# Loading each slice of mixing weights with two DMAs of 4 KB rows instead of one with 8 KB rows

## The edit

`Weights.load` issues two DMAs for a slice. Each moves half of the modes for all 128 partitions: 512 KB in rows of 4 KB. Both raise the semaphore of the slot by 16, and `arrived` waits for both halves. Slots, order and the times at which loads are issued are the same.

```diff
 class Weights:
 
+    PARTS = 2
...
     def load(self, eng, r):
         s = r % self.SLOTS
-        eng.dma_start(self.slots[s], self.dram[r]).then_inc(self.loaded[s], 16)
+        for part in range(self.PARTS):
+            at = slice(part * MODES * C // self.PARTS, (part + 1) * MODES * C // self.PARTS)
+            eng.dma_start(self.slots[s][:, at], self.dram[r][:, at]).then_inc(self.loaded[s], 16)
 
     def arrived(self, eng, r):
-        eng.wait_ge(self.loaded[r % self.SLOTS], 16 * (r // self.SLOTS + 1))
+        eng.wait_ge(self.loaded[r % self.SLOTS], 16 * self.PARTS * (r // self.SLOTS + 1))
```

## The computation

```python
def _L0_conv_ref(X, W_res, b_res, fw0, fw1):
    res = X @ W_res + b_res
    X_ft = jnp.fft.rfft2(Xc, s=(r, r), norm='ortho')
    top = jnp.einsum('bixy,ioxy->boxy', X_ft[:, :, :modes, :modes], w0)
    bot = jnp.einsum('bixy,ioxy->boxy', X_ft[:, :, r - modes:, :modes], w1)
    ...
    return jax.nn.silu(Xo + res)          # Xo: the inverse transform of top and bot

def _L1_conv_ref(X, kernel_re, kernel_im):
    Xf = jnp.fft.rfftn(X, axes=(-3, -2), norm='forward')
    Yf = Yf.at[:, :M0F, :M1].set(jnp.einsum('xyij,bxyj->bxyi', kernel[:M0F, :M1], Xf[:, :M0F, :M1]))
    Yf = Yf.at[:, -M0B:, :M1].set(jnp.einsum('xyij,bxyj->bxyi', kernel[-M0B:, :M1], Xf[:, -M0B:, :M1]))
    return jnp.fft.irfftn(Yf, axes=(-3, -2), s=(s1, s2), norm='forward')

x = x + _L0_conv_ref(_gn(x), ...)
x = x + _L1_conv_ref(_gn(x), ...)
```

## The kernel as it stood

| | before |
|---|---|
| time, median of 3 runs | 367.31 us |
| the profiled execution's own time | 369.19 us |
| its span on the slowest core | 367.4 us (cores: 360.6 to 367.4) |
| busy PE / DVE / ACT / POOL | 81% / 51% / 49% / 17% of the span |
| chain that ended last | PE 58%, DMA 13%, DVE 11%, issue 7%, SPq 6% |
| DMA | 86.45 MB in 17,773 packets, mean 235 GB/s |
| loads of weight slices | 33 of 1024 KB, on SyncE's queue |

### Profiler output for the unedited kernel

The page is one execution under the profiler, slowest core; times in us unless marked ns, Lnnn a source line. Parts: engine busy times, 40 slices in busy tenths (PEclk is TensorE's granted clock), DMA queues, the critical chain, the costliest instruction groups (busy, mean ns, idle before and its releaser), DMA issues.

```text
span 367.4 us, 7185 instructions; the slowest of 8 cores (360.6 to 367.4 us)
## 1 busy us (share of the span) xinstructions
PE 296.8 (81%) x2884; PEld 209.0 (57%) x2884; DVE 189.1 (51%) x420; ACT 178.7 (49%) x335; POOL 62.0 (17%) x91
## 2 busy tenths in 40 slices
PE   0768788879557799999979999999986866878790
PEld 0223223258456799999857677733465755656550
DVE  0223343254320874767653565587463322699992
ACT  1457677062110864565554555567542212786740
POOL 0000500020000302222000000000020001998940
PEclk9999999887988756999998999999998869596855
DMA  7999999978997003757672557174039991299997
GB/s 145 318 330 336 334 343 332 348 257 317 312 310 254 1 0 117 202 198 191 210 271 92 170 204 305 66 269 191 1 118 299 318 346 75 121 374 351 340 351 293
DMA packets 17773, 86.45 MB, mean 235 GB/s; under 512 B 2432, under 2 KB 3148, under 8 KB 11468
## 3 DMA queue, kind: packets, MB, share of 16 engines
q1 hardware_dynamic: 16704, 85.25, 69.0%
q10 hardware_dynamic: 1036, 0.74, 0.8%
HBM read 69.20 MB, written 16.78 MB: 234 GB/s over the span
## 4 chain that ended last, share of the span: by engine, by line
PE 58%; DMA 13%; DVE 11%; issue 7%; SPq 6%; POOL 1%; ACT 1%; DVEq 0%; ACTq 0%; POOLq 0%
PE k_banks L893 15%; PE k_banks L603 12%; DMA k_x<-in_x 11%; PE k_banks L203 8%; DVE k_x L1117 5%; SPq L415 5%; PE k_banks L313 4%; PE k_banks L807 4%; PE k_banks L780 3%; PE k_banks L1068 3%; PE k_banks L212 3%; PE k_banks L580 3%; DMA p_xt<-in_xt 2%; DVE p_g L1107 1%; DVE p_table_table L630 1%
## 5 line engine op out<-in xcount | busy, mean ns | idle before, releaser
L203 PE MATMUL k_banks<-k_x,k_rows_h 128*64 128x512 f32 x256 | 64.3, 624 | 21.8 <-DMA k_x<-in_x 21.8
L893 PE MATMUL k_banks<-k_wscaled,p_xt 128*128 128x128 f32 x512 | 69.9, 291 | 2.3 <-DMA p_xt<-in_xt 2.1
L893 PEld LDWEIGHTS k_banks<-k_wscaled,p_xt 128*128 128x128 f32 x512 | 65.4, 204 | 4.5 <-issue 3.3
L995 DVE TENSOR_TENSOR k_x<-k_x,k_banks 128x1024 f32<-128x1024 f32 x32 | 39.1, 1221 | 42.6 <-ACT k_banks L949 42.6
L949 ACT ACTIVATE k_banks<-k_banks 128x1024 f32<-128x1024 f32 x32 | 32.3, 1008 | 41.8 <-PE k_banks L807 41.8
L203 PEld LDWEIGHTS k_banks<-k_x,k_rows_h 128*64 128x64 f32 x256 | 16.1, 140 | 50.5 <-issue 33.7
L468 ACT ACTIVATE first_squares<-k_x 128x1024 bf16<-128x1024 f32 x32 | 33.5, 1049 | 19.6 <-DMA k_x<-in_x 19.6
L1117 DVE TENSOR_TENSOR k_x<-k_x,k_banks 128x1024 f32<-128x1024 f32 x32 | 37.6, 1213 | 3.7 <-PE k_banks L1068 3.6
L1068 PE MATMUL k_banks<-p_g,k_inv_h 102*128 102x512 f32 x64 | 30.6, 572 | 6.8 <-DVE k_x L1117 5.6
L484 DVE COPY w_rows<-k_banks 128x512 f32<-128x512 f32 x16 | 11.1, 692 | 45.9 <-PE k_banks L203 45.9
L603 PE MATMUL k_banks<-w_ring,m_xw_xw 128*32 128x128 f32 (+1 forms) x540 | 21.3, 302 | 9.1 <-issue 7.2
(11 more groups left out here) (105 smaller groups left out, 384.0 us busy)
## 6 DMA issues: line engine op xcount, KB each, us to landing
w_ring<-in_w SPq DMA_DIRECT2D x27, 1024.0 KB, 13.2
k_x<-in_x SPq DMA_DIRECT2D x16, 1024.0 KB, 30.0
p_xt<-in_xt SPq DMA_DIRECT2D x32, 512.0 KB, 4.3
out<-k_x SPq DMA_DIRECT2D x32, 512.0 KB, 5.8
late_ring<-in_w SPq DMA_DIRECT2D x4, 1024.0 KB, 13.9
m_w<-in_w SPq DMA_DIRECT2D x2, 1024.0 KB, 10.1
first_raw_sel<-in_sel ACTq DMA_DIRECT2D x1, 310.0 KB
f_cols<-in_cols_w SPq DMA_DIRECT2D x1, 170.0 KB, 7.6
```

The source lines that it names most:

```text
L203: mm = self.nc.tensor.matmul(self.pd(n)[RP * a:RP * (a + 1)], self.k["rows_h"][:, j * RP:(j + 1) * RP], src(a, j), start=(j == 0), stop=(j ...
L893: nc.tensor.matmul(by_column[:, :, 2 * i:2 * i + 2], xt[:, slot(n), (i * J + j) * P:(i * J + j + 1) * P], k["wscaled"][:].rearrange("p (o ...
L995: nc.vector.tensor_tensor(here, here, z[:, n % 2].rearrange("p j (c w) -> p j c w", w=WB), ALU.add).then_inc(added, 1)
```

## Expected

It took instruction-fetch stalls to bound the mixing stages, with the weights' arrival as the next limit. Gains of 4 us and 3 us less 1 us for issues gave 6 us, so 361.3 us, range 355.5 to 367.5.

## Measured

Change in run time: +1.9%.

With each slice loaded by two DMAs the kernel takes 374.98 us, the median of 4 runs (373.35 to 376.31), against 367.88 us for the kernel before on the same chip: a ratio of 1.0188 with a 95% interval of 1.0143 to 1.0232. It is slower by some 7 us. The prediction was 361.3 us.

A forecast was written before the change was run, and what follows sets the result against it.

The forecast's parts named there:

- That TensorE stalls for its next block of instructions while the DMA engines are full: Mixing stages: five stalls, 15.6 us in sum, read as instruction fetches standing behind weight rows in the DMA engines.
- That smaller DMAs halve the wait of such a fetch: Mixing stages: if a fetch waits for turns, halved turns bring 7.6 us towards 3.8 and most stalls go.
- the whole gain of 7 us before costs: Fewer stalls were to save 4 us in the first mixing stage and 3 in the second.
- this way out: Mixing stages: a fetch waits for bytes, not turns, and nothing moves; within 1% had chance 0.33.
- That loads with 4 KB rows need not be slower: Weight loads: 4 KB rows were to cost no rate, since stores with such rows move 351 GB/s.
- That the arrival of the weights becomes the limit: First mixing stage: 8 slices from 83.8 us need 27 us at 313 GB/s; stage ends near 115, not 119.
- That 33 more issues cost 1 us: Weight loads: 33 more issues of 0.33 us were to take 1 us off the gain.
- The strongest way to the other side: Weight loads lose 5% of their rate, 33 slices take about 5 us more, fetches return little: 371 us; no own chance.

## Looking back

### Why the prediction was wrong

The main cause of the 7 us is the place of the halves in DRAM. Each of the two DMAs read pieces of 4 KB that begin 8 KB apart, and with that spacing the parts of a slice land unevenly: 7.2 us lie between the first and the last, against 4.1 with packed halves. Slices are then late, and TensorE, which had waited 0.45 us for weights in the first mixing stage (median of the cores), waited 5.4 us. On the slowest core these waits took the place of stalls that no semaphore had ended, 9.9 us of them before and 4.6 now. What made its first stage 5.4 us longer was the matmuls themselves: 32.9 us busy instead of 27.6, at a mean granted clock of 0.66 instead of 0.83. Both the long waits and the lower clock go when the halves are packed; that the waits bring the clock down is the likely reading, and no run tried it apart. The same two DMAs with each half packed in DRAM ran at 1.0002 of the time before, with the pieces 12 KB apart at 1.0007, and with 16 KB at 1.0100, where the change itself was at 1.0188. That the spacing is the cause is shown by these runs, for the one with 12 KB above all, which differs from the change in the spacing alone; which part of the memory path is then unevenly loaded is not. In the Trainium skill, the page "DMA: Bandwidth & Descriptors", section "Latency and other measured facts", tells of copies that slow down when rows lie 512 KiB or larger powers of two from each other and recover with 4 KB of padding, and calls the aliasing of memory channels an inference. This case agrees in kind, at a spacing as small as 8 KB, though with 4 KB pieces and a loss that is small in the mean rate: 4 KB of padding took the ratio from 1.0188 to 1.0007.

Point by point:

- **That TensorE stalls for its next block of instructions while the DMA engines are full.** The trace agrees. In the first stage of the kernel before TensorE resumed every 7.6 to 7.7 us, with one packet of 0.02 MB on the instruction queue in such a time. The trace has these packets one by one, of 16,384 bytes each: they end at 94.30, 101.73 and 109.48 us, and TensorE resumes 1.3 to 1.5 us after each, at 95.61, 103.21 and 110.95. This is a reading of the traces alone; no run took the fetches away. (At 313 GB/s, 7.6 us are 2.3 slices and not 2.4; nothing hangs on it.) The Trainium skill, "Runtime: NRT & Kernel Launch", section "Instruction fetch mechanics", has instructions refilled in blocks of 16 KiB by a DMA queue of the sequencer; the packet's 16,384 bytes agree.
- **That smaller DMAs halve the wait of such a fetch, from 7.6 towards 3.8 us, so that the stalls mostly go.** This step failed, and with it the whole gain of 7 us before costs. With the change long stalls remain, 2.83 us at 89.70 and 4.66 us at 282.61; where they are fewer, TensorE waits for weights instead. With packed halves, where the loads cost nothing extra, TensorE stalled 8.3 us in the slowest core's first stage (9.9 before; medians of the cores 7.95 and 8.5) and resumed at 92.95, 100.55, 108.17 and 115.20 us, every 7.0 to 7.6 us, again 1.3 to 1.5 us after such a packet had ended. A packet's own time was 0.9 to 1.3 us in both kernels, so most of the 7.6 us passes before it starts. Half the DMA and half the row therefore left the wait where it was. The prediction had named this way out, that a fetch waits for bytes and nothing moves, and the kernel with packed halves behaves like that: 367.95 us.
- **That loads with 4 KB rows need not be slower, since the stores have such rows and move 351 GB/s.** True of the row's length: one DMA per slice with 4 KB rows gave 1.0009. The step failed in what was compared, and so the loads' own loss, which came to 7 us, was put at nothing. The rows of a store follow each other in DRAM; those of the change do not. The comparison looked at the length of the rows and not at the distance between them.
- **That the arrival of the weights becomes the limit.** It did, but from the other side: not since TensorE became faster, but since slices land later. One issued at 95.24 us landed at 117.3, 22.08 us later; in the kernel before, the slowest load into the same tile took 18.6.
- **That 33 more issues cost 1 us.** Not seen: the kernel with packed halves has the same 66 DMAs and ran at 1.0002. The term itself had no working behind it, as 33 issues of 0.33 us are 10.9 us of the issuing queue.
- **The strongest way to the other side, 371 us by a 5% lower rate.** Its direction came true and its mechanism only in small part: over 92 to 108 us the median rate of the cores fell by 2%, from 320.5 to 313.5 GB/s. The rest is lateness of the last part of each slice, which a rate does not show, and the lower clock that came with it. That 371 us lies near the measured 374.98 is therefore in part luck.

### What to carry to other kernels

To split a load by columns changes the addresses of each DMA, not just its size: look at the distance between its rows in DRAM. Twice and four times the row were slow here, three times was not, so pack the halves on the host or pad. A mean rate hides this; the share of busy DMA engines as a burst of transfers runs out shows it, and so does a wait for weights that has no counterpart in the bytes moved. A wait is not the whole price either: read the busy time and the granted clock of the stage beside it, since on the slowest core here the waits only changed places and the matmuls became slower. A gain that rests on how a queue is served wants a measured service of another size beside it, before a stall is counted as won.

### What the runs showed of the hardware

- Pieces of 4 KB that begin 8 KB or 16 KB apart are slow for the kernel (1.0188 and 1.0100), pieces 12 KB apart or packed are not (1.0007 and 1.0002). One DMA of 2 KB rows, packed in four pieces, cost 1.0176; one of 4 KB rows 1.0009.
- With each slice loaded by two DMAs of 64 partitions in 8 KB rows, the cores moved a median of 239 GB/s from 92 to 108 us (228 on the slowest), against 320.5 in the kernel before with its loads of 128 partitions; the kernel took 411.15 us. The Trainium skill, "SBUF — State Buffer", section "Door 1: The DMA port swizzle (why `[64,N]` ≈ `[32,N]`)", says that partitions 0 to 63 reach half of the ports that a DMA writes through, and 64 to 127 the other half, with 196 GB/s at 1 MiB for 64 partitions. The rate here lies between that and the one of the kernel before, so it agrees in direction.
- TensorE resumed from its stalls without a known releaser every 7.0 to 7.6 us with packed 4 KB rows in DMAs of 512 KB, and every 7.6 to 7.7 us with 8 KB rows in DMAs of 1 MB, each time 1.3 to 1.5 us after a packet of 16,384 bytes on the instruction queue had ended. What sets that time stays open.
- At a granted clock of 0.50 TensorE took 2.13 us for 36 matmuls of one slice, and 1.12 us for 35 of the same form at full clock.
